# Mixing large and small expert tiles in the first loop of a two-layer mixture-of-experts kernel

## The chip, the core and the metric

The kernel runs on one core of a Trainium2 chip. The metric is device microseconds (us) of one execution; lower is better. Three runs of the kernel before gave 446.69 us as their median (444.95 to 450.89).

## What is computed

The input is 2048 tokens of 128 features. Two mixture-of-experts layers follow each other. Each has eight experts, picks two of them per token and adds their weighted outputs to the residual. Cut to what matters, the reference is:

```python
x = x + attn(layernorm(x))     # first layer: mLSTM-like experts
x = x + ffn(layernorm(x))      # second layer: gated FFN experts

def expert(x):                 # first layer, for one expert e
    xn = layernorm(x) * ln_w
    x_m, z = split(xn @ w_up)               # 256 + 256
    conv = x_m * conv_w[:, -1] + conv_b
    ca = conv * sigmoid(conv)
    q, k, v = headwise(ca), headwise(ca), headwise(x_m)
    ig = concat(q, k, v) @ ig_w + ig_b
    qk = sum(q * k) per head / 8
    h = qk / (max(abs(qk), exp(-ig)) + 1e-6) * v
    hs = (layernorm_per_head(h) * on_w + skip_w * ca) * silu(z)
    return x + hs @ w_down
```

The kernel computes an expert only for the tokens that picked it. The tokens are sorted by expert into tiles, so a tile has one expert, a list of row numbers to gather by and a list to scatter by.

## The kernel before

A prologue loads the inputs, normalises them, prepares one weight record for each expert and works out the routing. The 4096 token-expert pairs are cut into tiles. With up to 127 rows of padding for each expert, 39 blocks of 128 rows are needed. The first loop treats them as 16 tiles of 256 rows (large, two blocks or `halves`) and 7 tiles of 128 rows (small, one block). In the kernel before, tiles 0 to 15 are the large ones and 16 to 22 the small ones. `halves(j)` gives the blocks of tile j and `unit(j)` its first block in the index lists. A second loop for the other layer follows, with 39 tiles of 128 rows, and is not touched.

The first loop is written out in full, step by step, on every engine. Each engine has its own order and waits on the semaphores of the others. A step s works on several tiles at once:

- TensorE (lines 956 to 1021), in this order: the k-q projection of tile s (`project(A...)`, recorded at L949, output from `wraw`), V of s (L969), the gate sums of s (L974), the convolution projection of s+1 (L949), transposes of V of s-1 (L990), the q-k sums of s (L996, semaphore `s_qk`), the down projection of s-2 (L1006), transposes of the gathered rows of s+2 (L1014) and the z projection of s+1 (L949). V of s waits for `s_h1` of tile s-2, because it reuses that tile's banks.
- VectorE (lines 1220 to 1292): product for tile s (L1230), z gate of s (L1237), scaled V of s-1 (L1243), input gate of s (L1248, L1252), variance of s (L1254), then the cell chain of s, which starts with L1258 when `s_qk` has come (L1258 to L1268), the activations `ca` of s+1 (L1295, two chunks, with L1277 and L1282 of s around them), and h and hs of s-1 (L1287, L1292). TensorE's next k-q projection waits for the L1295 chunks.
- GpSimd (lines 609 to 617): a power for tile s (L614), then the scatters of tile s-2 (L575) and the gathers of tile s+4 (L564), one indirect DMA for each block. The scatters that follow the power of tile s-1 run during VectorE's step s, and so belong to tiles s-3 and s+3.
- ScalarE (lines 723 to 769): tanh, copies out of PSUM, squares, exp.
- SyncE (lines 389 to 411): one 523 KB record and one 128 KB down weight for each tile.

"Head" in what follows is the time from the start of L1230 of tile s to the start of L1258 of tile s; "tail" is the time from there to L1230 of tile s+1. Head and tail together are one step.

Of the kernel before, what the change touches and what calls it, by code (L numbers as in the profile page):

```python
# [24 lines left out]
E, TOPK = 8, 2  # L25
# [6 lines left out]
HV = TS // P  # L32
NA = (TOPK * NTOK + E * (P - 1)) // P
NBIG = TOPK * NTOK // TS
NSM = NA - HV * NBIG
# [16 lines left out]
REC = IB + NH  # L52

K, CELL_QK = 7, 5
GATE, UP, DOWN, REC2 = 0, I, 2 * I, 2 * I + CH * D


def at_least(eng, sem, value):

    if not isinstance(value, int) or value > 0:  # L60
        eng.wait_ge(sem, value)


def program(nc, hidden, gate_w, ln_w, w_up, conv_w, conv_b, q_w, k_w, v_w, ig_w, ig_b, on_w,
            skip_w, w_down, router_w, f_gate, f_up, f_down, out):
    with ExitStack() as ctx:
        def sb(name, shape, dt=F32):
            return ctx.enter_context(nc.sbuf_tensor(name, shape, dt))
# [72 lines left out]
        expert = [sb(f"expert{l}", [1, LNT[l] + 1], I32) for l in range(2)]  # L141
# [156 lines left out]
        def steps(eng, step, l, lag, head=1):  # L298

            w, n = WAYS[l], LNT[l]
            full = (n - w) // w
            for j in range(head * w):
                step(j // w, j % w)
            with eng.Fori(head, full) as u:
                for b in range(w):
                    step(u, b)
            for j in range(full * w, n + lag):
                step(j // w, j % w)  # L310

        def tile1(j):

            return 0 <= j < NT

        def halves(j):

            return HV if j < NBIG else 1

        def unit(j):  # L320

            return HV * j if j < NBIG else j + NBIG

        def first(buf, j):

            return buf[:, :, 0:halves(j) * P]

        def landed(j):

            return sum(16 * halves(i) for i in range(j % RG, j + 1, RG))  # L330

        def scattered(j):

            return sum(16 * halves(i) for i in range(j % RY, j + 1, RY)) if j >= 0 else 0

        def active(l, u, b, back=0):

            return not isinstance(u, int) or 0 <= WAYS[l] * u + b - back < LNT[l]
# [6 lines left out]
        def quarter(c):  # L345

            return slice(c * TT // 4, (c + 1) * TT // 4)


        @block.sync  # L350
        def _(sp):
            for c in range(4):
                sp.dma_start(x[:, quarter(c), :], x_v[:, quarter(c), :]).then_inc(s_x[c], 16)
            sp.dma_start(gate[:], gate_w).then_inc(s_gate, 16)
            r = E * CH
            for m, w in enumerate((conv_b, on_w, skip_w)):
                sp.dma_start(raw3[m * r:(m + 1) * r, :], w.rearrange("e (c p) -> (e c) p", c=CH)).then_inc(s_raw, 16)
            sp.dma_start(raw3[3 * r:3 * r + E, :], ln_w).then_inc(s_raw, 16)
            sp.dma_start(raw3[3 * r + E:3 * r + 2 * E, :], router_w).then_inc(s_raw, 16)
            sp.dma_start(rec[:, :, IB:IB + NH], ig_b.unsqueeze(0).to_broadcast([P, E, NH])).then_inc(s_ib, 16)  # L360
            sp.dma_start(wraw[:], w_up.rearrange("e d n -> d e n")).then_inc(s_wraw, 16)

            sp.wait_ge(s_raw, 16 * 10)
            sp.dma_start(wd1[:], w_down.rearrange("e (c p) d -> p e c d", p=P)).then_inc(s_late, 16)
            sp.dma_start(rec2[:, :, GATE:GATE + I], f_gate.rearrange("e d n -> d e n")).then_inc(s_late, 16)
            sp.dma_start(rec2[:, :, UP:UP + I], f_up.rearrange("e d n -> d e n")).then_inc(s_late, 16)
            for c in range(CH):
                sp.dma_start(rec2[:, :, DOWN + c * D:DOWN + (c + 1) * D],
                             f_down.rearrange("e (c p) d -> p e c d", p=P)[:, :, c, :]).then_inc(s_late, 16)


            sp.wait_ge(s_xn, 2)
            sp.dma_start(xrows[0].rearrange("(p i) d -> p i d", i=TT), xn[:]).then_inc(s_rows[0], 16)


            sp.wait_ge(s_exp[0], 1)
            sp.wait_ge(s_rec, E)
            sp.wait_ge(s_par2, 3)
            sp.wait_ge(s_kq, 2 * E)
            sp.wait_ge(s_wc, E)  # L380
            sp.wait_ge(s_wz, E)
            sp.wait_ge(s_late, 80)

            def load_expert(l, u, b, body):

                if active(l, u, b):
                    body(sp.value_load(expert[l][0:1, bass.ds(WAYS[l] * u + b, 1)], min_val=0, max_val=E - 1))

            def load1(j):

                if tile1(j):
                    b = j % RB
                    at_least(sp, s_ig, j - RB + 1)
                    at_least(sp, s_cask, j - RB + 1)
                    at_least(sp, s_h1, j - RB + 1)
                    e = sp.value_load(expert[0][0:1, j:j + 1], min_val=0, max_val=E - 1)
                    sp.dma_start(rbuf[:, b, :], rec[:, bass.ds(e, 1), :].rearrange("p a n -> p (a n)"))\
                        .then_inc(s_wbuf[0][b], 16)

            def load_down(j):  # L400

                if tile1(j):
                    b = j % RB
                    at_least(sp, s_y[0], j - RB + 1)
                    e = sp.value_load(expert[0][0:1, j:j + 1], min_val=0, max_val=E - 1)
                    sp.dma_start(wdbuf[:, b], wd1[:, bass.ds(e, 1), :, :].rearrange("p a c d -> p (a c) d"))\
                        .then_inc(s_wdbuf[b], 16)

            for j in range(NT + 1):
                load1(j)  # L410
                load_down(j - 1)

            def load_pairs(l):
                for b in range((RY, WAYS[1])[l]):
                    done = 16 * ((LNT[1] - b + WAYS[1] - 1) // WAYS[1])
                    if l == 0:
                        done = max(scattered(j) for j in range(b, NT, RY))
                    sp.wait_ge(s_scat[l][b], done)
                yv = yrows[l][0:PAIRS, :].rearrange("(p m) d -> p m d", p=P)
                for c in range(4):  # L420
                    m = PAIRS // P // 4
                    sp.dma_start(ypair[:, c * m:(c + 1) * m, :], yv[:, c * m:(c + 1) * m, :])\
                        .then_inc(s_yin[l][c], 16)
            load_pairs(0)

            sp.wait_ge(s_x1[1], 4)
            sp.dma_start(xrows[1].rearrange("(p i) d -> p i d", i=TT), x1[:]).then_inc(s_rows[1], 16)
            sp.wait_ge(s_exp[1], 1)
            sp.wait_ge(s_late, 80)

            def load2(u, b):
                def body(e):
                    at_least(sp, s_y[1], 4 * u + b - 3)
                    sp.dma_start(r2buf[:, b, :], rec2[:, bass.ds(e, 1), :].rearrange("p a n -> p (a n)"))\
                        .then_inc(s_wbuf[1][b], 16)
                load_expert(1, u, b, body)
            steps(sp, load2, 1, 0)
            load_pairs(1)
            for c in range(4):
                m = TT // 4  # L440
                sp.wait_ge(s_out, c + 1)
                sp.dma_start(out_v[:, c * m:(c + 1) * m, :], xres[:, c * m:(c + 1) * m, :])\
                    .then_inc(s_st_out, 16)
            sp.wait_ge(s_st_out, 64)
# [22 lines left out]
        def _(pool):  # L467
# [89 lines left out]
            def gather1(j):  # L557

                if not tile1(j):
                    return  # L560
                b = j % RG
                at_least(pool, s_xtp[0], j - RG + 1)
                for h in range(halves(j)):
                    g.indirect_dma_start(  # L564
                        xg[:, b, h, :], None, xrows[0],
                        bass.IndirectOffsetOnAxis(ap=gidx[0][:, unit(j) + h:unit(j) + h + 1], axis=0)).then_inc(s_gath[0][b], 16)
# [491 lines left out]
        def _(dve):  # L1058
# [161 lines left out]
            def loop1(s):  # L1220

                b, r = s % 2, s % RB
                up, back, ahead = tile1(s), tile1(s - 1), tile1(s + 1)
                kb, kr, nb = (s - 1) % 2, (s - 1) % RB, (s + 1) % 2
                n, kn = halves(s), halves(s - 1)
                base = K * s
                if up:
                    dve.wait_ge(s_a, s + 1)
# [68 lines left out]
            for s in range(-1, NT + 1):  # L1297
                loop1(s)
# [53 lines left out]
```

## Time and profile before

| | |
|---|---|
| median of 3 runs | 446.69 us (444.95 to 450.89) |
| the profiled execution's own time | 448.92 us |
| its span, first to last instruction | 447.2 us |
| busy share of the span | TensorE 66%, VectorE 56%, GpSimd 53%, ScalarE 37% |
| first loop, first L1230 to last L1230 | 67.31 to 233.21 us |

The profile is a record of one execution. A row of a timeline gives start, duration, engine, line, operation, the tiles written and read, the count of instructions merged in it, and in brackets the idle time ahead of it and what ended that. Ends of matmuls are modelled: a row shows when TensorE took the instruction, and the engine that waits for its result shows when the result was announced. "<-issue" means that the profile shows nothing that was waited for.

### The profile page before, as it was taken

The page shows a single profiled execution, that of the slowest core. Times are in us where ns is not written, and L with a number is a line of the kernel's source. Part 1 is how long each engine was busy: PE and PEld are TensorE (multiplying, and loading weights), DVE is VectorE, ACT ScalarE, POOL GpSimd, SP SyncE. Part 2 cuts the span into 40 slices and gives each one's busy share as a digit, 9 for nine tenths or more (in the row PEclk, how much of TensorE's full clock was granted, in tenths as well). Part 3 has the DMA queues.
Part 4 walks back from the last instruction along what each step waited for, and adds up shares of the span by engine and source line. Part 5 has one row for each costly group of instructions (what it writes and reads, how often), then busy time and mean ns, then how long its engine had stood idle before and what let it go on. Part 6 is the DMA issues. An engine that isn't in the chain of part 4 may idle for free. (4 is left out here: it accounts for less than half of the span.)

```text
span 447.2 us, 7013 instructions
## 1 busy us (share of the span) xinstructions
PE 296.8 (66%) x1809; PEld 260.6 (58%) x1809; DVE 251.4 (56%) x880; ACT 165.4 (37%) x532; POOL 236.0 (53%) x259
## 2 busy tenths in 40 slices
PE   1839859997897887888883073346686665676610
PEld 1839648786786776677872062235675555565510
DVE  5868936877767766767683665932232212312317
ACT  3519735554454454444551160012332212422300
POOL 5998373575775765565543130235555475555520
PEclk9999959999999999988795555559679888868975
DMA  4494261242242242243420502044344433434434
GB/s 118 171 290 105 95 253 31 75 157 95 85 154 96 97 143 90 79 146 88 149 86 24 188 0 94 1 166 147 141 155 162 152 136 147 170 137 147 153 123 182
DMA packets 27086, 56.22 MB, mean 126 GB/s; under 512 B 5568, under 2 KB 12672, under 8 KB 26800
## 3 DMA queue, kind: packets, MB, share of 16 engines
q1 hardware_dynamic: 21872, 45.41, 27.5%
q0 software_dynamic: 4992, 10.23, 8.3%
q8 instruction: 12, 0.20, 0.2%
q10 hardware_dynamic: 192, 0.23, 0.2%
q14 instruction: 18, 0.15, 0.1%
HBM read 16.93 MB, written 8.26 MB: 56 GB/s over the span
## 5 line engine op out<-in xcount | busy, mean ns | idle before, releaser
L1322 DVE SCALAR_TENSOR_TENSOR wraw<-xn,psum 128x256 f32<-128x256 f32 x39 | 16.4, 420 | 97.5 <-ACT xn L799 82.5
L588 POOL DMA_INDIRECT xg<-xrows,gi x39 | 37.7, 967 | 54.9 <-ACT gi L720 25.4
L614 POOL TENSOR_TENSOR rh<-c2ve,neghalf 128x8 f32<-128x8 f32 (+1 forms) x23 | 34.1, 1482 | 52.8 <-DVE c2ve L1282 51.1
L1046 PE MATMUL psum<-yx,blocks 128*128 128x128 f32 x312 | 55.4, 335 | 0.7 <-issue 0.7
L942 PE MATMUL psum<-blocks,x1T 128*128 128x128 f32 x156 | 33.1, 349 | 29.2 <-DVE x1T L1325 25.7
L1046 PEld LDWEIGHTS psum<-yx,blocks 128*128 128x128 f32 x312 | 50.8, 246 | 2.5 <-issue 1.4
L564 POOL DMA_INDIRECT xg<-xrows,gidx x39 | 40.1, 1028 | 18.4 <-issue 11.4
L949 PE MATMUL psum<-yx,blocks 128*128 128x256 f32 (+1 forms) x184 | 47.1, 383 | 1.1 <-DMA blocks<-rec 1.1
L942 PEld LDWEIGHTS psum<-blocks,x1T 128*128 128x128 f32 x156 | 27.9, 252 | 31.9 <-ACT yx L776 16.9
L600 POOL DMA_INDIRECT yrows<-yx,si x39 | 38.5, 986 | 14.6 <-issue 11.5
L575 POOL DMA_INDIRECT yrows<-yx,sidx x39 | 39.4, 1009 | 11.7 <-issue 9.0
L949 PE MATMUL psum<-wraw,blocks 128*128 128x256 f32 (+1 forms) x92 | 23.8, 385 | 19.7 <-DVE wraw L1295 19.3
L799 ACT ACTIVATE xn<-psum 128x256 f32<-128x256 f32 x39 | 15.0, 384 | 56.4 <-PE psum L1046 29.3
L949 PEld LDWEIGHTS psum<-yx,blocks 128*128 128x128 f32 x184 | 32.0, 209 | 3.4 <-ACT yx L766 1.5
L949 PEld LDWEIGHTS psum<-wraw,blocks 128*128 128x128 f32 x92 | 16.0, 207 | 27.0 <-issue 25.7
L1306 DVE SCALAR_TENSOR_TENSOR x<-blocks,wh,x 128x128 f32<-128x128 f32 x64 | 17.9, 346 | 17.6 <-DMA blocks<-yrows 17.3
L936 PE MATMUL psum<-ident,xg 128*128 128x128 f32 x39 | 14.3, 368 | 18.4 <-DMA xg<-xrows,gi 17.9
L1006 PE MATMUL psum<-blocks,x1T 128*128 128x128 f32 x156 | 25.8, 310 | 0.6 <-ACT yx L769 0.6
L741 ACT ACTIVATE x1T<-psum 128x512 f32<-128x512 f32 (+1 forms) x23 | 12.2, 532 | 37.2 <-PE psum L974 31.5
L969 PE MATMUL psum<-blocks,yx 128*128 128x260 f32 x78 | 23.3, 415 | 2.6 <-issue 0.4
L820 PE MATMUL psum<-ident,x 128*128 128x128 f32 x32 | 8.9, 432 | 23.9 <-ACT x L648 23.7
L736 ACT ACTIVATE wraw<-wraw,blocks 128x256 f32<-128x256 f32 (+1 forms) x46 | 19.3, 468 | 13.8 <-DVE h L1287 13.6
(200 smaller groups left out, 706.3 us busy)
## 6 DMA issues: line engine op xcount, KB each, us to landing
blocks<-rec SPq DMA_DIRECT2D x39, 384.0 KB
blocks<-rec SPq DMA_DIRECT2D x23, 523.0 KB
blocks<-yrows SPq DMA_DIRECT2D x8, 512.0 KB, 5.4
blocks<-wd SPq DMA_DIRECT2D x23, 128.0 KB
wraw<-in_L_attn_w_up SPq DMA_DIRECT2D x1, 2048.0 KB, 20.2
x<-in_L_attn_hidden_states SPq DMA_DIRECT2D x4, 256.0 KB, 4.3
rec<-in_L_ffn_w_gate SPq DMA_DIRECT2D x1, 1024.0 KB, 15.4
rec<-in_L_ffn_w_up SPq DMA_DIRECT2D x1, 1024.0 KB, 9.5
```

Source lines behind the costliest of these rows:

```text
L564: g.indirect_dma_start(xg[:, b, h, :], None, xrows[0], bass.IndirectOffsetOnAxis(ap=gidx[0][:, unit(j) + h:unit(j) + h + 1], axis=0)).then ...
L575: g.indirect_dma_start(yrows[0], bass.IndirectOffsetOnAxis(ap=sidx[0][:, unit(j) + h:unit(j) + h + 1], axis=0), yx[:, (j + 2) % RY, 0, h * ...
L588: g.indirect_dma_start(xg2[:, b, :], None, xrows[l], bass.IndirectOffsetOnAxis(ap=gi2[:, b:b + 1], axis=0))\
L600: g.indirect_dma_start(yrows[l], bass.IndirectOffsetOnAxis(ap=si2[:, b:b + 1], axis=0), yb2[:, b, :], None)\
L614: g.tensor_tensor(rh[:, 0:n], c2ve[:, 0:n], neghalf[:, 0:n * NH].rearrange("p (h k) -> p h k", h=n), ALU.pow).then_inc(s_rh, 1)
L736: ins = a.activation(cask[:, b, c, 0:halves(s) * P], ca[:, b, c, 0:halves(s) * P], ACT.Copy, scale=rbuf[:, r, SK + c:SK + c + 1])
L942: ins = t.matmul(dst[:, 0:D], hh2[:, kb, c, :], r2buf[:, kb, DOWN + c * D:DOWN + (c + 1) * D], start=(c == 0), stop=(c == CH - 1))
L949: return t.matmul(dst[:, c * TS:c * TS + n], rbuf[:, j % RB, col + c * P:col + (c + 1) * P], src[:, 0:n], start=True, stop=True)
L969: ins = t.matmul(VP[b][:, h, 0:I + NH], xin(s)[:, h * P:(h + 1) * P], rbuf[:, r, WV:WV + I + NH], start=True, stop=False, skip_group_check ...
L1006: ins = t.matmul(Y[:, h * D:(h + 1) * D], hs[:, j % 2, c, h * P:(h + 1) * P], wdbuf[:, j % RB, c, :], start=(c == 0), stop=(c == CH - 1))
L1046: ins = t.matmul(bank[4 + b][:, o:o + P], r2buf[:, b, o:o + P], xT2[:, b, :], start=True, stop=True)
L1306: ins = v.scalar_tensor_tensor(xres[:, i, :], ypair[:, TOPK * i + k, :], wh[l][:, i, k:k + 1], xres[:, i, :], ALU.mult, ALU.add)
```

## The change

A list `ORDER` maps the position j in the loop to the tile that is worked on there. It starts with two large tiles and goes on with seven groups of two large tiles and a small one. Position 4 is the first small tile, then 7, 10, 13, 16, 19 and 22. Sizes, index columns and the expert number are looked up through it. The tiles, their count, their work and the number of DMAs stay the same. The last hunk only keeps VectorE from looking up a position outside the list.

```diff
@@ -52,6 +52,8 @@
 K, CELL_QK = 7, 5
+SPARE = NBIG - 2 * NSM
+ORDER = list(range(SPARE)) + [t for k in range(NSM) for t in (SPARE + 2 * k, SPARE + 2 * k + 1, NBIG + k)]
 GATE, UP, DOWN, REC2 = 0, I, 2 * I, 2 * I + CH * D
@@ -315,11 +317,11 @@
         def halves(j):
 
-            return HV if j < NBIG else 1
+            return HV if ORDER[j] < NBIG else 1
 
         def unit(j):
 
-            return HV * j if j < NBIG else j + NBIG
+            return HV * ORDER[j] if ORDER[j] < NBIG else ORDER[j] + NBIG
@@ -393,7 +395,7 @@
-                    e = sp.value_load(expert[0][0:1, j:j + 1], min_val=0, max_val=E - 1)
+                    e = sp.value_load(expert[0][0:1, ORDER[j]:ORDER[j] + 1], min_val=0, max_val=E - 1)
...
@@ -1222,7 +1224,7 @@
-                n, kn = halves(s), halves(s - 1)
+                n, kn = (halves(s) if up else 0), (halves(s - 1) if back else 0)
```

The line numbers of the changed kernel are 2 higher from line 55 on. On GpSimd, in the middle of the first loop, the kernel before issues two scatters and two gathers around every power:

```order
L575 DMA yrows<-yx,sidx 9088x128 x2
L564 DMA xg<-xrows,gidx 128x128 x2
L614 TENSOR_TENSOR rh<-c2ve,neghalf 128x8
L575 DMA yrows<-yx,sidx 9088x128 x2
L564 DMA xg<-xrows,gidx 128x128 x2
L614 TENSOR_TENSOR rh<-c2ve,neghalf 128x8
```

At the same place (row 96 of the engine's list) the changed kernel has:

```order
L577 DMA yrows<-yx,sidx 9088x128
L566 DMA xg<-xrows,gidx 128x128
L616 TENSOR_TENSOR rh<-c2ve,neghalf 128x4
L577 DMA yrows<-yx,sidx 9088x128 x2
L566 DMA xg<-xrows,gidx 128x128 x2
L616 TENSOR_TENSOR rh<-c2ve,neghalf 128x8
L577 DMA yrows<-yx,sidx 9088x128 x2
L566 DMA xg<-xrows,gidx 128x128 x2
L616 TENSOR_TENSOR rh<-c2ve,neghalf 128x8
```

Since the order repeats after three tiles, and scatters and gathers belong to the tiles three positions behind and ahead, the step of a small tile gets one scatter and one gather, and that of a large tile two and two. The power ahead of them belongs to the neighbouring tile.

On VectorE, the tail of a step, from the first L1295 on. In the kernel before, in the middle of the large tiles:

```order
L1295 SCALAR_TENSOR_TENSOR wraw<-xn,pre 128x256
L1277 TENSOR_TENSOR c2v<-var,c 128x8
L1295 SCALAR_TENSOR_TENSOR wraw<-xn,pre 128x256
L1282 TENSOR_SCALAR c2ve<-c2v 128x8
L1287 SCALAR_TENSOR_TENSOR h<-psum,blocks,wraw 128x256 x2
L1292 TENSOR_TENSOR x1T<-h,wraw 128x512
```

In the changed kernel, for a large tile that follows a small one:

```order
L1297 SCALAR_TENSOR_TENSOR wraw<-xn,pre 128x256
L1279 TENSOR_TENSOR c2v<-var,c 128x8
L1297 SCALAR_TENSOR_TENSOR wraw<-xn,pre 128x256
L1284 TENSOR_SCALAR c2ve<-c2v 128x8
L1289 SCALAR_TENSOR_TENSOR h<-psum,blocks,wraw 128x128 x2
L1294 TENSOR_TENSOR x1T<-h,wraw 128x2x128
```

What moved: the operations on the tile before (L1287 and L1292) have the width of a small tile inside a large tile's step, and in the other two kinds of step the widths are mixed in their own way.

## Rows read from the trace of the kernel before

**Rows 1.** Windows: length, busy PE, PEld, DVE, ACT, POOL, then granted clock, DMA.
```profile
96.11:180.53 84.42, 72.81 (x462) 61.56 (x461) 61.63 (x202) 40.66 (x92) 55.59 (x50) 1.00 0.31 110
...
204.45:211.32 6.87, 4.79 (x36) 4.29 (x36) 4.25 (x21) 3.06 (x10) 3.68 (x4) 1.00 0.42 128
211.32:217.82 6.50, 6.50 (x30) 6.33 (x29) 4.42 (x21) 3.38 (x11) 4.29 (x5) 0.50 0.44 133
...
223.57:233.21 9.64, 7.99 (x58) 7.02 (x57) 8.35 (x42) 5.62 (x19) 4.15 (x5) 1.00 0.27 98
```

**Rows 2.** Timeline of VectorE (start, us, ...), large steps 8 and 9.
```profile
134.43 0.17 DVE L1258 SCALAR_TENSOR_TENSOR negqk<-psum,eig 128x8 f32<-128x8 f32 x1 [1.65 <-PE psum L996]
...
135.57 0.42 DVE L1295 SCALAR_TENSOR_TENSOR wraw<-xn,pre 128x256 f32<-128x256 f32 x1
...
136.40 0.87 DVE L1287 SCALAR_TENSOR_TENSOR h<-psum,blocks,wraw 128x256 f32<-128x256 f32 x2
...
137.91 0.68 DVE L1230 TENSOR_TENSOR wraw<-psum,wraw 128x512 f32<-128x512 f32 x1
...
142.87 0.17 DVE L1258 SCALAR_TENSOR_TENSOR negqk<-psum,eig 128x8 f32<-128x8 f32 x1 [1.53 <-PE psum L996]
```

**Rows 3.** Timeline of TensorE, large step 9 and the start of step 10.
```profile
137.37 1.11 PE L969 MATMUL psum<-blocks,yx 128*128 128x260 f32 x4
...
139.13 1.11 PE L949 MATMUL psum<-yx,blocks 128*128 128x256 f32 x4
140.08 0.60 PE L990 MATMUL psum<-ident,vs 128*128 128x128 f32 x4
140.52 0.95 PE L996 MATMUL psum<-headsum,wraw 128*128 128x4 f32 x8
...
144.59 1.10 PE L949 MATMUL psum<-wraw,blocks 128*128 128x256 f32 x4 [1.03 <-DVE wraw L1295]
```

**Rows 4.** Timeline of GpSimd, large step 9.
```profile
136.58 1.68 POOL L614 TENSOR_TENSOR rh<-c2ve,neghalf 128x8 f32<-128x8 f32 x1 [1.80 <-DVE c2ve L1282]
138.45 1.05 POOL L575 DMA_INDIRECT yrows<-yx,sidx  x1 [0.20 <-issue]
...
141.08 1.00 POOL L564 DMA_INDIRECT xg<-xrows,gidx  x1 [0.30 <-issue]
```

**Rows 5.** Timeline of all engines, small step 17, which has a gather.
```profile
203.04 1.04 POOL L614 TENSOR_TENSOR rh<-c2ve,neghalf 128x4 f32<-128x4 f32 x1 [1.29 <-DVE c2ve L1282]
...
206.22 0.51 PE L996 MATMUL psum<-headsum,wraw 128*128 128x4 f32 x4
...
206.93 1.00 POOL L564 DMA_INDIRECT xg<-xrows,gidx  x1 [0.30 <-issue]
...
208.68 0.16 DVE L1258 SCALAR_TENSOR_TENSOR negqk<-psum,eig 128x4 f32<-128x4 f32 x1 [1.80 <-remote]
...
210.23 0.68 PE L949 MATMUL psum<-wraw,blocks 128*128 128x128 f32 x4 [1.94 <-DVE wraw L1295]
```

**Rows 6.** Timelines of TensorE, then VectorE, small step 21, which has no gather.
```profile
228.25 0.68 PE L969 MATMUL psum<-blocks,yx 128*128 128x260 f32 x2
...
229.13 0.69 PE L949 MATMUL psum<-yx,blocks 128*128 128x128 f32 x4
229.73 0.44 PE L990 MATMUL psum<-ident,vs 128*128 128x128 f32 x2
230.00 0.51 PE L996 MATMUL psum<-headsum,wraw 128*128 128x4 f32 x4
...
230.58 0.15 DVE L1258 SCALAR_TENSOR_TENSOR negqk<-psum,eig 128x4 f32<-128x4 f32 x1
...
232.23 0.60 DVE L1287 SCALAR_TENSOR_TENSOR h<-psum,blocks,wraw 128x128 f32<-128x128 f32 x2
...
233.21 0.42 DVE L1230 TENSOR_TENSOR wraw<-psum,wraw 128x256 f32<-128x256 f32 x1
```

**Rows 7.** Timeline of TensorE after the last tile's step.
```profile
239.14 1.06 PE L1006 MATMUL psum<-blocks,x1T 128*128 128x128 f32 x4
```

More of the change, by code:

```diff
@@ L404, in load_down @@
                     at_least(sp, s_y[0], j - RB + 1)
-                    e = sp.value_load(expert[0][0:1, j:j + 1], min_val=0, max_val=E - 1)
+                    e = sp.value_load(expert[0][0:1, ORDER[j]:ORDER[j] + 1], min_val=0, max_val=E - 1)
                     sp.dma_start(wdbuf[:, b], wd1[:, bass.ds(e, 1), :, :].rearrange("p a c d -> p (a c) d"))\
```

## The prediction

> **What bounds the kernel now.** I read the windows by stretch first, then the timelines of VectorE, TensorE and GpSimd over single steps. The change touches only the first loop. Positions 4 to 21 of it take 96.11 to 233.21 us, 137.1 us of the span of 447.2. Ten large steps, 4 to 13, take 84.42 us [rows 1], so 8.44 each; the small ones 17 and 18 take 6.87 and 6.50, and the last two small steps 9.64 together, 4.82 each [rows 1]. No engine is full in them. A step is a loop between TensorE and VectorE: the q-k sums (L996) release L1258; after the tail of VectorE TensorE goes on with the next tile, and its next q-k sums end the head.
>
> The tail of a large step is 137.91 - 134.43 = 3.48 us [rows 2], that of a small one 233.21 - 230.58 = 2.63 [rows 6]. VectorE works without a break in both. The head of large step 9 is 142.87 - 137.91 = 4.96 [rows 2]. The work in it takes less: V starts 0.54 before L1230 (137.37 against 137.91) [rows 2, 3]. V and gate sums take 1.76 us, the convolution projection 0.95, the transposes 0.44 and the q-k sums 0.95 [rows 3], so they end at +3.56 (141.47). VectorE gets the result only at 142.87, 1.40 later. In small step 21 the gap is 230.58 - 230.51 = 0.07 us [rows 6]. What differs is the gather. In step 9 L1258 starts 1.79 us after the first L564 (141.08) [rows 2, 4], in small step 17 1.75 us after it (206.93 to 208.68), although the q-k sums had ended at 206.73 [rows 5]. Step 21 has no gather. So I read the head as "first gather + 1.8 us" wherever the q-k sums end near that gather. I can't say what holds the result back, only where it is released.
>
> **The change, part by part.** Work and number of instructions stay. What changes is who stands beside whom. The steps repeat in threes: a is a large tile after a small one, b a large tile ahead of a small one, c the small tile. Everything is counted from the step's L1230.
>
> *Tails.* L1287 is 0.87 for a large and 0.60 for a small tile before [rows 2, 6]. The tails differ by 0.85. I give 0.27 to L1287, as much to L1292, 0.26 to the two L1295 and 0.05 to the rest (the split of the last three is an estimate; the sum doesn't depend on it). Then a is 3.48 - 0.54 = 2.94, b 3.48 - 0.26 = 3.22, c 3.48 - 0.05 = 3.43. Together 9.59, as much as 2 x 3.48 + 2.63 before. Price nothing.
>
> *Heads, by TensorE's work.* Small tiles take 0.88 for V and gate sums, 0.60, 0.27 and 0.51 for the rest [rows 6]. So a is -0.54 + 1.76 + 0.95 + 0.27 + 0.95 = 3.39 and b, where V starts 0.27 later since L1292 is short, 3.48. c is -0.54 + 0.88 + 0.95 + 0.44 + 0.51 = 2.24; the scaled V of a large tile comes late there, and I take 2.4 (estimate). Together 9.3, against 2 x 3.56 + 2.0 = 9.1 for three steps before.
>
> *Heads, by the gather.* The power starts 1.33 before L1230 and takes 1.68, the first scatter is at +0.54 and the first gather at +3.17, two scatters later [rows 2, 4]. The small power takes 1.04 [rows 5]. In a the power is small: scatter at -0.10, gather at +2.53, release at 4.33. In b the power is large but starts late, since L1287 and L1292 behind it are small (-0.79): scatter at 1.08, gather at 3.71, release at 5.51. In c there is one scatter: gather at about 1.85, release at 3.65. Heads 13.49, tails 9.59: 23.08 us for three steps. Two large steps and a small one with a gather now cost 2 x 8.44 + 6.50 to 6.87 = 23.4 to 23.8.
>
> *Sum.* Positions 4 to 18 are five groups: 115.4. Position 19 still has a gather, 3.65 + 3.43 = 7.08; 20 and 21 have none and take 3.39 + 2.94 = 6.33 and 3.48 + 3.22 = 6.70. Total 135.5 against 137.1: **-1.6**. The gain of the groups is given back because the two steps without a gather are small ones today.
>
> *TensorE's clock.* In b TensorE has no work from about 4.6 until 1.55 us after L1258 (208.68 to 210.23 [rows 5]), that is 7.06: 2.5 us idle. [...] If the fall lies over c, its chain takes 2 x 2.78 - 0.54 = 5.02 instead of 3.65: +1.4. If it also lies over a, the chain of 3.93 doubles and the head is 7.3 instead of 4.33: +3.0 more. I take the first price in two groups of five: **+2.8**. Bounds: 0, and 5 x 4.4 = 22. [...]
>
> *The end of the loop.* The tile before the last becomes large, at half clock: its down projection takes twice the 1.06 us of today [rows 7], +1.06; the head of position 22 +0.3; its h and hs +0.3 beyond what the power hides; its second scatter +0.8 of 1.3. **+2.5**, between 1 and 4; the last three are estimates from the rows above.
>
> *Free.* SyncE's loads keep their number and sizes, and TensorE shows no wait for them. Positions 0 to 3 stay within a microsecond.
>
> In all -1.6 + 2.8 + 2.5 = +3.7. The profiled execution took 448.92 us, 2.2 above the median; I add the difference to the median: 446.69 + 3.7 = **450.4 us**.
>
> **The rivals.**
> 1. *The hold goes away, faster.* In b the q-k sums end at 3.48, 0.23 before the first gather. If that frees them, b falls from 5.51 to 3.48, five times 2.0, and the clock's 2.8 go too: 437.6. If a and c are freed as well, heads are 9.3 instead of 13.49: 426.6. Against it: step 17's q-k sums ended 0.20 before the gather and were held [rows 5]. Chances 0.13 and 0.06.
> 2. *The clock falls in each group, over c and a, slower.* 5 x 4.4 instead of 2.8: 469.6. Three groups of five: 461. [...] Chances 0.09 for all and 0.15 for about three.
> 3. *The lateness belongs to the sums, not to the gather.* L1258 then comes 1.40 (large) or 1.95 (small, 206.73 to 208.68) after their end: heads 4.79, 4.88 and 4.35, three steps 23.6: 453. Step 21's 0.07 speaks against. [...] Chance 0.10.
> 4. Forecast: 0.47, its own range 446 to 455.
>
> **How the numbers follow.** Two per cent, about what a measurement of this kernel tells from no change, is 437.8 and 455.6. Slower is rival 2, 0.24. Faster is 0.06 and about half of the 0.13 at 437.6, together 0.13; same is the rest, 0.63. The range from 437.5 to 461 leaves out the two ends.
>
> **What would show it.** Lines are 2 higher in the changed kernel. L1260 should start 1.8 us after the step's first gather (L566), 5.5 us after L1232 in b and 4.3 in a; the clock should read 0.50 in one or two short stretches between 100 and 215 us; three steps should take 23 to 24 us; and the last L1232 should stand at about 234 us. I am wrong if L1260 comes right after the q-k sums, or if half clock covers large tiles.

## The result and the profile after

| | before | changed |
|---|---|---|
| median of 42 runs each | 445.74 us (441.38 to 453.24) | 448.92 us (443.70 to 518.49) |
| ratio to before | | 1.0058, 95% interval 1.0034 to 1.0081 |
| the profiled execution's own time, span | 448.92 us, 447.2 us | 447.08 us, 445.3 us |
| first L1230 to last L1230 (L1232) | 67.31 to 233.21 us | 67.19 to 231.12 us |

A ratio compares the faster executions of both kernels, while a median and a range are over all of them, with one of the changed kernel's at 518.49 us and a mean granted clock of 0.56, and its next longest at 457.12. The changed kernel is 0.6% slower by the ratio, 2.6 us; the medians are 3.2 us apart. This is clear of the noise of 42 runs and far within 2%. The forecast was 450.4, a ratio of 1.008, with "same" as the likeliest. The two profiled executions stand the other way round (before is 3.2 us above its median, changed 1.8 below its own), so their spans don't give the sign. What they give is the price of each kind of step.

The windows of the changed kernel answer to [rows 1]. The columns are those of the windows before: length, busy time of PE, PEld, DVE, ACT and POOL, granted clock, DMA. The lines are the large steps 5 and 6, the clock's first low stretch, the small steps 7, 10, 13, 16 and 19, the positions 4 to 21 together, and the stretch from the last L1232 to the next stage.

```profile
101.69:110.45 8.76, 6.55 (x43) 5.62 (x42) 5.37 (x22) 4.32 (x11) 4.74 (x5) 1.00 0.30 107
110.45:119.26 8.81, 6.06 (x44) 5.35 (x43) 6.07 (x21) 3.67 (x11) 6.20 (x6) 0.98 0.29 105
118.90:122.30 3.40, 3.40 (x11) 2.74 (x11) 2.50 (x8) 0.98 (x4) 2.74 (x3) 0.50 0.50 188
119.26:126.64 7.38, 7.38 (x39) 6.24 (x38) 5.38 (x21) 3.84 (x10) 3.51 (x5) 0.79 0.36 110
142.72:150.09 7.37, 7.37 (x38) 6.32 (x37) 5.37 (x22) 3.83 (x10) 3.52 (x5) 0.77 0.36 112
165.51:173.71 8.20, 8.20 (x39) 7.04 (x38) 5.37 (x21) 3.83 (x10) 3.50 (x5) 0.72 0.34 99
189.24:195.26 6.02, 5.93 (x38) 4.89 (x37) 5.38 (x21) 3.73 (x10) 3.50 (x5) 1.00 0.45 135
210.51:217.68 7.17, 7.17 (x38) 6.33 (x37) 5.37 (x21) 3.83 (x10) 3.50 (x5) 0.76 0.36 112
95.67:231.12 135.45, 118.50 (x724) 102.60 (x723) 100.86 (x361) 67.78 (x164) 83.69 (x76) 0.93 0.34 114
231.12:248.51 17.39, 5.66 (x36) 4.71 (x34) 6.48 (x25) 1.78 (x6) 7.35 (x8) 0.70 0.22 73
```

A small step takes 6.02 us at full clock (1.00) and 7.2 to 8.2 where the clock is low in part of it (0.72 to 0.79 over the step). That happens behind four of the five large steps that stand ahead of one of them; the first small tile, at position 4, also took 6.02. Positions 4 to 21 take 135.45 us. The kernel before has such stretches too, two of them, and the rows ahead of the prediction show only the second, in step 18. The other lies over its small step 16:

```profile
197.62:204.73 7.11, 7.11 (x35) 7.11 (x34) 5.38 (x21) 2.90 (x10) 4.82 (x6) 0.52 0.39 121
```

One large step ahead of a small tile, step 9, from the timeline of all engines. It answers to [rows 2 to 4].

```profile
133.96 0.68 DVE L1232 TENSOR_TENSOR wraw<-psum,wraw 128x512 f32<-128x512 f32 x1
...
135.03 1.05 POOL L577 DMA_INDIRECT yrows<-yx,sidx  x1 [0.20 <-issue]
136.39 0.97 POOL L577 DMA_INDIRECT yrows<-yx,sidx  x1 [0.30 <-issue]
...
136.79 0.95 PE L998 MATMUL psum<-headsum,wraw 128*128 128x4 f32 x8
...
137.66 1.00 POOL L566 DMA_INDIRECT xg<-xrows,gidx  x1 [0.30 <-issue]
...
139.50 0.17 DVE L1260 SCALAR_TENSOR_TENSOR negqk<-psum,eig 128x8 f32<-128x8 f32 x1 [1.78 <-remote]
...
141.08 0.68 PE L951 MATMUL psum<-wraw,blocks 128*128 128x128 f32 x4 [2.12 <-DVE wraw L1297]
...
142.72 0.42 DVE L1232 TENSOR_TENSOR wraw<-psum,wraw 128x256 f32<-128x256 f32 x1
```

The sums (L998) end at 137.74, 0.08 after the first gather has started. VectorE goes on at 139.50, 1.84 us after that gather: head 5.54. TensorE then idles 2.12 us, and its clock reads 0.50 from 142.80 on, 1.7 us after it has gone on. The head of the large step after a small tile (step 8) is 131.01 - 126.64 = 4.37, 1.78 after the gather at 129.23. The small step 16, at full clock:

```profile
189.24 0.42 DVE L1232 TENSOR_TENSOR wraw<-psum,wraw 128x256 f32<-128x256 f32 x1
189.78 1.05 POOL L577 DMA_INDIRECT yrows<-yx,sidx  x1 [0.20 <-issue]
191.14 0.98 POOL L566 DMA_INDIRECT xg<-xrows,gidx  x1 [0.30 <-issue]
...
191.28 0.51 PE L998 MATMUL psum<-headsum,wraw 128*128 128x4 f32 x4
191.82 0.16 DVE L1260 SCALAR_TENSOR_TENSOR negqk<-psum,eig 128x4 f32<-128x4 f32 x1
```

Here the sums end at 191.79, 0.65 after the gather's start, and VectorE takes them at once: head 2.58, not "gather + 1.8".

### The profile page after: what moved, and what is told of

It reads as the page before. It is cut to its first block and busy times, and to the rows that moved or that the text cites. A ratio compares the mean times of both kernels' runs of the same rounds, so it can differ in the third digit from the quotient of the medians.

```text
span 445.3 us, 7013 instructions
## 1 busy us (share of the span) xinstructions
PE 295.0 (66%) x1809; PEld 257.6 (58%) x1809; DVE 252.5 (57%) x880; ACT 167.0 (38%) x532; POOL 236.5 (53%) x259
## 2 busy tenths in 40 slices
DMA packets 27086, 56.22 MB, mean 126 GB/s; under 512 B 5568, under 2 KB 12672, under 8 KB 26800
## 5 line engine op out<-in xcount | busy, mean ns | idle before, releaser
L1048 PE MATMUL psum<-yx,blocks 128*128 128x128 f32 x312 | 53.9, 329 | 5.3 <-ACT yx L791 4.6
L1048 PEld LDWEIGHTS psum<-yx,blocks 128*128 128x128 f32 x312 | 48.9, 239 | 7.7 <-issue 4.2
L951 PE MATMUL psum<-yx,blocks 128*128 128x256 f32 (+1 forms) x184 | 49.2, 395 | 1.1 <-DMA blocks<-rec 1.1
L944 PE MATMUL psum<-blocks,x1T 128*128 128x128 f32 x156 | 30.7, 329 | 22.2 <-DVE x1T L1327 19.9
L944 PEld LDWEIGHTS psum<-blocks,x1T 128*128 128x128 f32 x156 | 25.6, 233 | 25.4 <-DVE x1T L1327 11.1
L951 PEld LDWEIGHTS psum<-yx,blocks 128*128 128x128 f32 x184 | 32.5, 211 | 3.9 <-ACT yx L768 1.4
L1008 PE MATMUL psum<-blocks,x1T 128*128 128x128 f32 x156 | 23.9, 294 | 0.6 <-ACT yx L771 0.6
L791 ACT ACTIVATE yx<-psum 128x128 f32<-128x128 f32 x39 | 10.8, 277 | 35.7 <-PE psum L938 30.4
```

What stands on the lines that cost most here:

```text
L944: ins = t.matmul(dst[:, 0:D], hh2[:, kb, c, :], r2buf[:, kb, DOWN + c * D:DOWN + (c + 1) * D], start=(c == 0), stop=(c == CH - 1))
L951: return t.matmul(dst[:, c * TS:c * TS + n], rbuf[:, j % RB, col + c * P:col + (c + 1) * P], src[:, 0:n], start=True, stop=True)
L1008: ins = t.matmul(Y[:, h * D:(h + 1) * D], hs[:, j % 2, c, h * P:(h + 1) * P], wdbuf[:, j % RB, c, :], start=(c == 0), stop=(c == CH - 1))
L1048: ins = t.matmul(bank[4 + b][:, o:o + P], r2buf[:, b, o:o + P], xT2[:, b, :], start=True, stop=True)
```

## The experiments

Two theories stood for the late announcement of the q-k sums: a gather holds them until 1.8 us after its start, or the lateness belongs to TensorE's own chain. Two more came with the runs: any indirect DMA does it that starts about when the sums end, or it is the third indirect DMA in a row, of whatever kind.

**1. The kernel before without gathers on GpSimd.** In both kernels the gathers of tiles 4 to 22 went to SyncE as plain transfers of consecutive rows.

```diff
+            def gather_rows(j):
+                if RG <= j < NT:
+                    at_least(sp, s_xtp[0], j - RG + 1)
+                    for h in range(halves(j)):
+                        at = (unit(j) + h) % TT * P
+                        sp.dma_start(xg[:, j % RG, h, :], xrows[0][at:at + P, :]).then_inc(s_gath1[j % RG], 16)
...
                 load1(j)
+                gather_rows(j)
...
                 scatter1(s - 2)
-                gather1(s + RG)
```

> The kernel before, with the gathers of tiles 4 to 22 issued by SyncE as plain transfers of 128 consecutive rows beside the weight record, at the same place in the step; the rows are then not those of the tile, so the values are not the reference's, the work is. Only GpSimd's indirect gathers are gone from the loop; its scatters stay. Theory (a gather releases the q-k sums 1.8 us after its start): L1258 comes right after the q-k sums, head of a large step 3.6 instead of 5.0, large step 7.1 us, the small steps with a gather 5.0 to 5.7; twelve large steps save 1.4 each and the small ones 3 in all, about 20 us, ratio near 0.955. Rival (the lateness belongs to TensorE's own chain): heads stay at 5.0, ratio 1.00.

Measured: ratio 0.9718 to the kernel before (0.9627 to 0.9809). The timeline of all engines, large step 7:

```profile
117.45 0.68 DVE L1242 TENSOR_TENSOR wraw<-psum,wraw 128x512 f32<-128x512 f32 x1
117.98 1.03 POOL L585 DMA_INDIRECT yrows<-yx,sidx  x1 [0.20 <-issue]
119.32 0.96 POOL L585 DMA_INDIRECT yrows<-yx,sidx  x1 [0.30 <-issue]
...
120.06 0.95 PE L1005 MATMUL psum<-headsum,wraw 128*128 128x4 f32 x8
...
121.05 0.17 DVE L1270 SCALAR_TENSOR_TENSOR negqk<-psum,eig 128x8 f32<-128x8 f32 x1 [0.17 <-PE psum L1005]
...
124.54 0.68 DVE L1242 TENSOR_TENSOR wraw<-psum,wraw 128x512 f32<-128x512 f32 x1
```

Head 3.60, step 7.09 instead of 8.4 to 8.6. In every large step of the loop the sums are taken within 0.1 us of their end. The lateness doesn't belong to TensorE's chain: TensorE's work is the same here, and so are the bytes that the DMAs move (56.22 MB in both profiles). It goes with the indirect DMAs on GpSimd. The run changes their kind and the engine that issues them together, so it doesn't say which of the two counts. The hold isn't wholly gone: in the small step 18, with two scatters and no gather, VectorE takes the sums 1.1 us after their end.

```profile
192.83 1.03 POOL L585 DMA_INDIRECT yrows<-yx,sidx  x1 [0.20 <-issue]
...
194.17 0.96 POOL L585 DMA_INDIRECT yrows<-yx,sidx  x1 [0.30 <-issue]
...
194.24 0.51 PE L1005 MATMUL psum<-headsum,wraw 128*128 128x4 f32 x4
...
195.86 0.16 DVE L1270 SCALAR_TENSOR_TENSOR negqk<-psum,eig 128x4 f32<-128x4 f32 x1 [0.97 <-PE psum L1005]
```

The ratio missed the 0.955 that was expected. Between the two profiled executions positions 4 to 21 lose 18.8 us (118.35 against 137.10), near the 20 expected; the ratio gives 2.8%, 12.6 us. The profiled execution of the kernel before was a long one, 3.2 us above its median, which is part of the difference; the rest is not traced.

**2. The same in the changed kernel.**

> The same in the changed kernel (the values are again not the reference's). Theory: heads of 3.4, 3.5 to 3.8 and 2.5, three steps in 19 us instead of 23, no idle stretch of over 2 us in TensorE behind the large tile ahead of a small one, so no fall of the clock; about 20 us less than the changed kernel, and level with the kernel before without gathers within 3 us. Rival (own chain): no change.

Measured: 0.9819 (0.971 to 0.9929). Heads are 3.64, 3.9 and 2.57, and the clock doesn't fall between positions 4 and 21 (1.00). Three steps take 20.0 to 21.1 us. The expectation of 19 failed because small steps took 6.3 to 7.4: in step 7 TensorE waited 0.89 us for the replaced gather, a cost of the experiment. The kernel is 4.1 us slower by the medians than that of run 1 (436.60 against 432.46), a little more than the 3 expected.

**3 and 4. Gathers ahead of scatters,** before and changed.

```diff
-                scatter1(s - 2)
                 gather1(s + RG)
+                scatter1(s - 2)
```

> The kernel before, with the gathers of a step ahead of its scatters in GpSimd's order. Theory A (the gather holds the sums): the first gather is at +0.54, its release at 2.3, ahead of the end of the sums (3.56); heads 3.6, 17 us less, ratio 0.96. Theory B (any indirect DMA that starts about when the sums end holds them, here the scatters at +3.2 and +4.5): heads stay near 5.0, ratio 1.00. Own chain: 1.00 too.

> The changed kernel with gathers ahead of scatters. Theory A: gathers at +1.3 (after a small tile) and +1.07 (ahead of one) release at 3.1 and 2.9, so heads are TensorE's own 3.4 and 3.8; about 15 us less than the changed kernel. Theory B: heads as in the changed kernel (4.4, 5.5), no change.

Measured: 0.9936 (0.985 to 1.0022) for the kernel before, so no change that can be told, and 1.0239 (1.009 to 1.0389) for the changed one. The second is a miss: theory B expected the changed kernel's own time, 1.0058. From the timeline of the kernel before with gathers first, large step 5:

```profile
104.64 0.68 DVE L1230 TENSOR_TENSOR wraw<-psum,wraw 128x512 f32<-128x512 f32 x1
105.16 1.02 POOL L564 DMA_INDIRECT xg<-xrows,gidx  x1 [0.19 <-issue]
106.48 0.96 POOL L564 DMA_INDIRECT xg<-xrows,gidx  x1 [0.30 <-issue]
...
107.25 0.95 PE L996 MATMUL psum<-headsum,wraw 128*128 128x4 f32 x8
107.75 1.00 POOL L575 DMA_INDIRECT yrows<-yx,sidx  x1 [0.30 <-issue]
...
109.69 0.17 DVE L1258 SCALAR_TENSOR_TENSOR negqk<-psum,eig 128x8 f32<-128x8 f32 x1 [1.62 <-PE psum L996]
```

Now a scatter stands third, and the head is 5.05, as when a gather stood there. Theory A (the gather) falls; theory B (any indirect DMA) holds. In the large steps, two indirect DMAs at +0.5 and +1.9 don't hold the sums, be they scatters (run 1, taken within 0.1 us of their end) or gathers (step 2 of the kernel before, 0.08); with a third at +2.6 to +3.7 they are taken 0.3 to 2.5 us after their end (steps 4 to 15 of the kernel before, large steps 5 to 18 of the changed one).

Is it the count, or that the third starts when the sums end? One pair speaks for the count. In small step 16 of the changed kernel the second DMA starts 0.65 before the sums end, and they are taken at once; in its large step 8 the third starts 0.75 before their end (129.23 and 129.98), and they are held 1.03. But neither rule fits every step. With only two DMAs, the second starting near the end of the sums, small steps were late: step 19 of the kernel before by 1.0, step 18 of run 1 by 1.1, steps 6 and 7 of run 8 by 0.6. With three of them, small steps 16 and 18 of the kernel before, both at low clock (0.52 and 0.50), were not late, and large step 9 of run 9 only by 0.14. Nor is the release fixed: it comes 0.9 to 1.9 us after the start of the third in most large steps, and 3.2 after it in some (step 5 of the changed kernel, five steps of run 4). What exactly holds the sums stays open.

Run 4's profile shows where it lost time: the five large steps after a small tile have heads of 5.4 to 5.8, where the changed kernel had 4.37 in three, and the five small steps from 7 on took 7.1 to 8.6. Why the hold grows there isn't known, and only four executions were timed.

Run 3's profile also has what the changed kernel's lacks, half clock over the whole head of a large step (0.50 from 138.59 to 145.71). Its step 8 was held longer and TensorE idled 1.86 us; step 9 then took 11.50 us instead of 8.5:

```profile
138.59:150.09 11.50, 11.50 (x47) 10.46 (x46) 6.35 (x21) 3.98 (x9) 6.33 (x7) 0.57 0.23 82
```

**5. The gathers wait for the sums.** One wait more on GpSimd, in the kernel before:

```diff
                 scatter1(s - 2)
+                if tile1(s + RG) and tile1(s + 1) and s >= 1:
+                    pool.wait_ge(s_qk, s + 2)
                 gather1(s + RG)
```

> The kernel before, with one wait more: from step 1 on GpSimd starts its gathers only when the q-k sums of the running step are announced. The first two runs of this study without gathers and with gathers first say that the third indirect DMA in a row holds the sums, whichever it is. Theory: with only two ahead of the sums, heads of large steps fall from 5.0 to 3.6. The hold then falls on the results behind them (down projection, transposes, z), whose readers come later; I expect 0.5 us of it back at L1237. Large steps 7.6 instead of 8.5, twelve of them, small ones -1 each for two: about 12 us less, ratio 0.975. Rival (a hold moves to the next result at full price): step 8.5, ratio 1.00.

Measured: **0.9755** (0.9705 to 0.9805); the medians on the same chip are 428.70 and 441.55. Its timeline, large step 8:

```profile
125.41 0.68 DVE L1232 TENSOR_TENSOR wraw<-psum,wraw 128x512 f32<-128x512 f32 x1
126.31 1.05 POOL L575 DMA_INDIRECT yrows<-yx,sidx  x1 [0.19 <-issue]
127.66 0.97 POOL L575 DMA_INDIRECT yrows<-yx,sidx  x1 [0.30 <-issue]
...
128.07 0.95 PE L998 MATMUL psum<-headsum,wraw 128*128 128x4 f32 x8
129.06 0.17 DVE L1260 SCALAR_TENSOR_TENSOR negqk<-psum,eig 128x8 f32<-128x8 f32 x1
129.30 0.99 POOL L564 DMA_INDIRECT xg<-xrows,gidx  x1 [0.67 <-issue]
130.59 0.97 POOL L564 DMA_INDIRECT xg<-xrows,gidx  x1 [0.30 <-issue]
131.56 1.70 POOL L614 TENSOR_TENSOR rh<-c2ve,neghalf 128x8 f32<-128x8 f32 x1
132.55 0.68 DVE L1232 TENSOR_TENSOR wraw<-psum,wraw 128x512 f32<-128x512 f32 x1
```

Same instructions, gathers 0.7 us later, step 7.14 and the next 7.33 instead of 8.5. The ratio is the one expected, though the large steps are shorter than the 7.6 of the theory; as in run 1, the profiled loop gains more (positions 4 to 21 take 116.90 us instead of 137.10) than the ratio says. The give-back came in another place than expected: GpSimd's power now starts only when its gathers are out and ends late.

**6. The same wait in the changed kernel.**

> The same wait in the changed kernel. Theory: heads a 3.4 and b 3.8 instead of 4.4 to 5.8 and 4.6 to 5.6, small steps as they are at full clock (6.0), no long idle stretch of TensorE and so few falls of its clock: three steps 20.5 instead of 23.5, about 12 us less than the changed kernel, near 436. Rival (the hold moves): no change.

Measured: 0.9972 (0.9928 to 1.0016). The holds are gone (the sums are taken within 0.2 us from position 4 on) and so are the falls of the clock between positions 4 and 21 (1.00). In the profiled execution three steps take 20.4 to 21.0 us, as expected, and positions 4 to 21 take 123.46, 12.0 less than in the changed kernel. The ratio, though, gained only 0.9% on the changed kernel's 1.0058, about 4 us of the 12 expected, and the rest is not traced. Positions 4 to 21 are also 6.6 us longer than in run 5, the kernel before with the same wait. Part of that stands in the small step behind a large one:

```profile
197.89 2.24 POOL L616 TENSOR_TENSOR rh<-c2ve,neghalf 128x8 f32<-128x8 f32 x1
198.56 0.41 DVE L1234 TENSOR_TENSOR wraw<-psum,wraw 128x256 f32<-128x256 f32 x1
200.17 0.17 DVE L1237 TENSOR_TENSOR ss<-cc,rh 128x8 f32<-128x8 f32 x1 [1.20 <-POOL rh L616]
```

GpSimd's four DMAs and the large power of a large step reach over into the short step of the small tile, and VectorE waits 1.20 us for the power. These small steps take 6.5 to 7.3 us, where 6.0 was expected. With the small tiles in a row most small steps have only small powers around them. I read this as a cost of mixing as such; no run takes it away.

**7 and 10. TensorE's idle stretch filled.** Eight projections whose results nobody reads, behind the z projection of each large step ahead of a small tile. The second time the changed kernel itself (run 9) was timed beside it. In step 6 of run 10 the z projection and the filling together take 2.40 us, where the z projection alone takes 0.61 in step 9 of the changed kernel, so the filling is 1.8 us and not the 2.1 expected.

```diff
                         ins = project(Z, j, WZ, xin(j), c)
                     ins.then_inc(s_z, 1)
+                    if 4 <= s and halves(s) == HV and halves(j) == 1:
+                        for c in range(8):
+                            project(A, j, WZ, xin(j), c % CH)
```

> The changed kernel, with eight projections of 128 columns whose results nobody reads (2.1 us of TensorE work by its rows) behind the z projection in every large step ahead of a small tile, where TensorE would be idle for 2.5 us. Theory (the fall of the clock costs 1.4 us in the small step behind it): the clock row shows 1.00 through the loop, small steps 6.0 instead of 7.4, the changed kernel about 5 us faster, ratio to the kernel before about 0.995. Rival (small steps are held by the gather, not by the clock): small steps stay at 7.1 or above, no gain.

> The changed kernel as it is, timed on the same chip as the two below, so that their ratios can be compared. Expected 1.006 times the kernel before, with three to five falls of the clock in its loop and small steps of 7.2 to 8.2 us behind each.

> The changed kernel with eight unread projections (2.1 us of TensorE work) in every large step ahead of a small tile, as in the run before, now beside the changed kernel itself. If the falls of the clock are what the change pays, it is 3 to 5 us faster than the changed kernel (ratio 0.995 to 1.000 to the kernel before); if not, level with it (1.006).

Measured: filled 0.9976 (0.9932 to 1.002) and again 0.9981 (0.9931 to 1.0031); the changed kernel beside the second one 1.0129 (1.0061 to 1.0197), above the 1.006 that was expected of it. Windows over positions 4 to 21 and over small step 7, first filled, then not filled (this profiled execution, 456.55 us, was the longest of its runs):

```profile
97.13:226.39 129.26, 120.25 (x821) 105.22 (x820) 101.19 (x361) 67.05 (x164) 83.61 (x76) 1.00 0.36 119
120.73:126.75 6.02, 5.93 (x38) 4.89 (x37) 5.38 (x22) 3.73 (x10) 3.50 (x5) 1.00 0.42 133
```

```profile
99.17:237.08 137.91, 122.32 (x727) 107.04 (x725) 101.83 (x362) 67.12 (x164) 83.57 (x76) 0.89 0.33 112
122.72:131.02 8.30, 8.30 (x37) 7.50 (x36) 5.46 (x21) 3.54 (x9) 3.60 (x5) 0.65 0.30 98
```

With more work in TensorE the kernel is 1.5% faster by the ratios and 1.0% by the medians (443.37 against 447.96), because the granted clock stays at 1.00 over positions 4 to 21 in both filled runs (0.89 in run 9) and a small step takes 6.02 us, most of the time, instead of 7.2 to 8.3. So the falls of the clock are what makes the changed kernel slower than the kernel before. Without them it is level with it.

The length of one idle stretch doesn't decide alone. Step 5, a large step after a small tile, idles 2.21 us at its end in the changed kernel and in run 10 alike. In run 10 no fall follows (1.00 over step 6); in the changed kernel the clock falls to 0.50 at 118.90, after step 6 has idled 2.18 us once more. Step 18 of the changed kernel idles 1.29 us and a fall follows (0.76 over step 19), step 15 idles 1.23 and none does (1.00 over step 16).

**11. Half of the filling.**

> The same with four unread projections (1.05 us), which leaves 1.5 us of the 2.5 us idle stretch. The large steps of the kernel before idle 1.0 to 1.2 us and keep their clock, its small step 17 idles 1.9 us and loses it. Theory (the length of the idle stretch decides): fewer falls than without them, more than with eight, time between the two.

Measured: 1.0129 (1.005 to 1.0208). Its profiled execution has a single fall in the loop (at position 18, 0.80 over the step) and small steps of 6.0 to 6.2, but it was the fastest of six runs (441.72 us against a median of 447.14). The time says no gain, the profile says most of it. What the other runs looked like isn't known, so what idle time it takes stays open.

**8. Small tiles early, not mixed.** Three large, seven small, thirteen large.

```diff
-ORDER = list(range(SPARE)) + [t for k in range(NSM) for t in (SPARE + 2 * k, SPARE + 2 * k + 1, NBIG + k)]
+ORDER = list(range(3)) + list(range(NBIG, NT)) + list(range(3, NBIG))
```

> Another order: three large tiles, the seven small ones, thirteen large ones; nothing is mixed but the small block stands early. Theory (what an order does is set by which steps have no gather behind them and by the drain): the last three steps without a gather are now large and unheld, 7.0 to 7.1 instead of 8.5, -4.3; the small steps at positions 3 to 9 all have gathers, +1.2 each for three, +3.6; the end of the loop +3. In all +2, ratio 1.00 to 1.01. Rival (mixing as such costs something): no more than the kernel before.

Measured: 1.0032 (0.9989 to 1.0076), as expected. Its large steps 20 and 21, without a gather, take 7.1 instead of 8.5, and its seven small steps 4.7 to 5.7; no fall of the clock from position 3 on (1.00). In this one other order, where the small tiles stand hardly matters while they stand together. Its interval overlaps that of the changed kernel (1.0034 to 1.0081), so the two times alone don't tell standing together from mixing.

## Why the prediction was right, and where not

- **Tails.** Right: 2.95, 3.22 and 3.44 us against 2.94, 3.22 and 3.43. Only step 14's was longer, 3.31.
- **TensorE's work in the heads.** 3.34, 3.78 and 2.54 against 3.39, 3.48 and 2.4. The sum is 0.4 us too low for three steps, mostly in the large step ahead of the small tile.
- **Where GpSimd's gathers start.** Right: 2.59, 3.70 and 1.90 against 2.53, 3.71 and 1.85.
- **"First gather + 1.8".** The size was right in six of the ten large steps with gathers: 4.37 in steps 8, 14 and 17 against 4.33, 5.54 to 5.61 in steps 6, 9 and 12 against 5.51. Step 11 was free early at 3.63, steps 15 and 18 at 4.61 and 4.70, and step 5 was held until 5.80. The cause was wrong. It is not that the DMA is a gather: scatters hold the sums as well (run 3), and without a third indirect DMA ahead of their end the large steps are free (runs 1 and 5, from position 4 on taken 0.3 us after their end at most). The small step, with two of them, is not held at all: at full clock its head is 2.58, not 3.65. This term was 1.1 us too high in each of six small steps. The first rival (the hold goes away) came true in the small steps, which it had freed only together with all others. L1260 right after the q-k sums was the prediction's own sign of being wrong, and there it showed.
- **The clock.** The forecast put its falls down to TensorE's idle stretch in the large steps ahead of a small tile. That stretch was 2.12 to 2.20 us in three of them (2.5 forecast), 1.23 and 1.29 in the other two. With it filled, the granted clock reads 1.00 over positions 4 to 21 (runs 7 and 10); with it left as it is, 0.93 in the changed kernel and 0.89 in run 9. How long a stretch it takes isn't shown: the large steps of the kernel before that wait 1.0 to 1.2 us kept their clock (1.00), and so did step 5 of the changed kernel with 2.21. The term of 2.8, a fall in two groups of five, was my estimate, and no run shows it: four groups of five paid in the profiled execution, at 7.17 to 8.20 against 6.02, 6.0 us in all. The price of one, 1.5 us on average, was close to the 1.4 forecast. In the kernel before, step 18 at low clock (0.50) was no dearer than step 17, but step 17 was itself lengthened by the hold (and took 6.59 us, not 6.87: its L1230 starts at 204.73). In the changed kernel's profile the falls that cost time lay over small tiles, so the slow rival did not come there. Its price of 3.0 us for a large tile was about right: step 9 of run 3, at low clock (0.57 over the step), took 11.50 us instead of 8.5.
- **The sum.** The loop's positions 4 to 21 took 135.45 us. Predicted were 135.5 and 2.8 for the clock, 138.3. The difference of 2.9 is made up of the small steps' heads, where the absent hold (-6.4) is half made good by the dearer clock (+3.2), and of +0.9 and -1.1 for the heads of the two kinds of large steps and +0.5 for the tails.
- **The end of the loop.** From the last L1232 to the next stage 17.39 us, before 249.26 - 233.21 = 16.05. +1.3 instead of +2.5, inside the bounds of 1 to 4.
- **The total.** Loop and end together give -1.65 + 1.34 = -0.3 us between the two profiled executions, where the forecast had +3.7. The medians differ by +3.2, the two profiled executions by -1.8, so the parts don't add up to the measured change. The forecast took its parts from an execution that was longer than its median, had one term 6.4 us too high and another 3.2 too low, and came within 1.5 us of 448.92. That closeness is largely luck.

## What to carry to other kernels

Mixing large and small units in a pipelined loop doesn't average their costs: each step pairs the work of one with the waits of its neighbour, and the short unit inherits what the long one leaves behind (here a TensorE that has idled 2.12 us and whose clock then reads 0.50, and in run 6 GpSimd's power, for which VectorE waits 1.20 us). When a result is taken late though its engine had finished, look at which instructions of other engines always start just ahead of the late point, and move them behind it before changing the amount of work. Here one wait that delays two gathers by 0.7 us gave 2.4%, while the new order cost 0.6%.

## What was not expected of the hardware

- Three indirect DMAs from GpSimd in a row, about 1.3 us apart, go with TensorE results that are announced late, in most large steps 0.9 to 1.9 us after the start of the third, gather or scatter. With the gathers moved to SyncE as plain transfers the large heads went from 5.0 to 3.6 us, and with the gathers behind the sums to 3.6 to 3.9. Two in a row held nothing in the large steps (in runs 1 and 2 the sums were taken within 0.2 us of their end), but did in four small ones (0.6 to 1.1 us). Which part of the chip does this, and whether the count or the moment decides, was not settled.
- Adding 1.8 us of unread TensorE work to each of six steps made the kernel 1.5% faster (0.9981 against 1.0129), by keeping the granted clock at 1.00 (0.89 without it) over positions 4 to 21.
